# A graph network and expert FFN kernel: own rows added through the byte counts, and rows for the experts sent tile by tile

**Profiler page.** One profiled execution on the slowest core, in us unless ns is written; L12 is line 12 of the kernel. 1 busy time (PEld: TensorE's weight loads), 2 busy tenths in 40 slices (PEclk: granted clock), 3 DMA queues, 4 the chain that ended last, 5 costly groups with the idle time before them and its releaser, 6 DMA issues.

```text
span 2369.2 us, 40207 instructions
## 1 busy us (share of the span) xinstructions
PE 2197.8 (93%) x13600; PEld 1880.8 (79%) x13601; DVE 1257.1 (53%) x3027; ACT 1227.8 (52%) x2172; POOL 1150.7 (49%) x1033
## 2 busy tenths in 40 slices
PE   1689999999999999999997978899999999999997
PEld 1466666666668777777776878889999999999997
DVE  7686766777644333333334865554445554555443
ACT  2776666666634544444443744445544554544443
POOL 2627777777750277777771347661022332333222
PEclk9999999999999999999999989999999999999998
DMA  6368888888876688888887423320033333333222
GB/s 137 96 204 268 270 261 257 260 269 258 261 235 234 208 267 275 278 277 278 274 268 214 115 69 93 91 74 22 22 94 81 80 76 74 51 79 78 45 45 36
DMA packets 188525, 389.29 MB, mean 164 GB/s; under 512 B 30893, under 2 KB 114655, under 8 KB 187528
## 3 DMA queue, kind: packets, MB, share of 16 engines
q0 software_dynamic: 86560, 219.08, 34.1%
q1 hardware_dynamic: 75478, 137.24, 18.6%
q10 hardware_dynamic: 26386, 31.68, 4.2%
HBM read 276.40 MB, written 111.41 MB: 164 GB/s over the span
## 4 chain that ended last, share of the span: by engine, by line
PE 64%; POOL 5%; DVE 5%; DMA 4%; issue 4%; ACT 1%; DVEq 0%; ACTq 0%; SPq 0%; POOLq 0%
PE PS L1181 18%; PE PS L1367 13%; PE PS L1353 11%; PE PS L1197 5%; PE PS L1313 5%; POOL gathered_parts L717 4%; PE PS L1298 3%; DMA gathered_parts<-table,gnn 3%; PE PS L1117 2%; PE PS L1235 2%; PE PS L1244 2%; POOL slots L767 1%; DMA slots<-TMP,POS 1%; PE PS L1253 1%; PE PS L1336 1%
## 5 line engine op out<-in xcount | busy, mean ns | idle before, releaser
L717 POOL DMA_INDIRECT gathered_parts<-table,gnn x720 | 731.1, 1015 | 419.7 <-issue 176.7
L1181 PE MATMUL PS<-parts,counts 125*125 125x512 f32 x3000 | 909.8, 407 | 4.4 <-ACT counts L920 4.4
L1181 PEld LDWEIGHTS PS<-parts,counts 125*125 125x125 f32 x3000 | 544.5, 187 | 115.9 <-DVE parts L1545 2.8
L1619 DVE TENSOR_SCALAR slot_hot<-gnn 128x125 fp32r<-128x125 f32 x720 | 218.0, 305 | 386.7 <-PE PS L1197 385.5
L794 POOL DMA_INDIRECT out<-H,TOKEN x104 | 185.8, 1786 | 452.7 <-DVE TOKEN L1878 419.8
L1041 ACT ACTIVATE FT<-PS,B 128x256 f32<-128x256 f32 x416 | 174.5, 473 | 301.4 <-PE PS L1353 293.2
L885 ACT CAST staged_counts<-PS 128x500 uint8<-128x500 f32 (+1 forms) x390 | 241.0, 626 | 171.9 <-PE PS L1117 167.3
L1367 PE MATMUL PS<-weight,slot_gelu_parts 128*128 128x256 f32 x2496 | 313.3, 285 | 7.4 <-DVE slot_gelu_parts L1860 7.4
L1367 PEld LDWEIGHTS PS<-weight,slot_gelu_parts 128*128 128x128 f32 x2496 | 303.6, 191 | 9.3 <-DVE slot_gelu_parts L1860 9.3
L1353 PE MATMUL PS<-slot_feat_parts,weight 128*128 128x256 f32 x2496 | 308.2, 283 | 0.6 <-issue 0.6
L1353 PEld LDWEIGHTS PS<-slot_feat_parts,weight 128*128 128x128 f32 x2496 | 302.9, 190 | 1.1 <-issue 1.1
(11 more groups left out here) (231 smaller groups left out, 2443.4 us busy)
## 6 DMA issues: line engine op xcount, KB each, us to landing
kept_counts<-staged_counts SPq DMA_DIRECT2D x30, 781.2 KB, 5.4
table<-parts SPq DMA_DIRECT2D x50, 448.0 KB
slots<-gnn ACTq DMA_DIRECT2D x54, 265.0 KB, 5.2
H<-slots SPq DMA_DIRECT2D x51, 265.0 KB, 2.8
z<-gnn SPq DMA_DIRECT2D x100, 125.0 KB, 3.8
restaged_counts<-kept_counts SPq DMA_DIRECT2D x15, 781.2 KB, 6.5
staged_counts<-kept_counts SPq DMA_DIRECT2D x15, 781.2 KB, 6.6
gathered_parts<-table,gnn POOLq DMA_INDIRECT x720, 4.5
```

Of the source, the lines that this page charges most:

```text
L717: nc.gpsimd.indirect_dma_start(out=GATHERED[:, q % RING, s % PER, :].bitcast(F32), out_offset=None, in_=tables[layer], in_offset=bass.Indi ...
L1181: t = nc.tensor.matmul(sum_psum[0][i % 2], A32[0:NODE, h, :], H2[0:NODE, h, :], start=h == 0, stop=False)
L1619: v.tensor_scalar(HOT[:, n % HOTS, 0:NODE], IOTAN, DREL[:, s:s + 1], None, ALU.is_equal)\
```

**Old kernel.**

| What | Value |
|---|---|
| median of 3 runs | 2370.2 us |
| profiled execution, its own time | 2371.31 us |
| its span | 2369.2 us |
| TensorE matmul busy | 2197.8 us (93%) |
| VectorE busy | 1257.1 us (53%) |
| ScalarE busy | 1227.8 us (52%) |
| GpSimd busy | 1150.7 us (49%) |
| chain that ended last, share of TensorE | 64% |
| TensorE idle ahead of the shared FFN's second product (L1313) | 37.5 us |

**Reference program.**

```python
x = x + gnn(layernorm(x), edges)           # two layers
x = x + ffn(layernorm(x))

def gin_conv(x, src, dst, ...):
    agg = segment_sum(x[src], dst, num_segments=n)
    h = x + agg                            # each row is added to its sum once more
    h = relu(batchnorm(h @ W1 + b1, gamma, beta))
    return relu(h @ W2 + b2)

def ffn(x, ...):
    shared = gelu(x @ W1s + b1s) @ W2s + b2s
    topw, topi = top_k(softmax(x @ Wr), 2)
    ...                                    # topw scaled to sum 1, mask = topw at the experts chosen
    h = gelu(einsum('bsd,edf->bsef', x, W1p) + b1p)
    priv = einsum('bsef,efd->bsed', h, W2p) + b2p
    return shared + einsum('bsed,bse->bsd', priv, mask)
```

**Patch.** First, an identity in bytes (IDENT8) is made once. In layer 0 VectorE adds it to the staged byte counts of each dense tile, on the block of columns of the tile's own nodes, before the counts are spread or stored, so that the count of a row into itself is one higher in both layers. The identity matmul of each dense tile goes (60 in all), the sum is complete with the 50th matmul, and the slot tiles keep theirs. Second, `send` prepares one tile instead of four, and in the shared FFN each tile's send stands behind one of the four low parts of GELU instead of all four standing ahead of them.

```diff
+        IDENT8 = gnn_as("ident_counts", (128,), U8, 32)
...
                 def store_counts(tile):
                     sp.wait_ge(counts_kept, PAIRS * (tile + 1))
+                    sp.wait_ge(selves_added, tile + 1)
...
                     if layer == 0:
                         act.wait_ge(counts_kept, PAIRS * (tile + 1))
+                        act.wait_ge(selves_added, tile + 1)
...
                     t = nc.tensor.matmul(sum_psum[0][i % 2], A32[0:NODE, h, :], H2[0:NODE, h, :],
-                                         start=h == 0, stop=False)
+                                         start=h == 0, stop=h == TILES - 1)
                     if h % BH == BH - 1:
                         t.then_inc(applied, 1)
-                    if h == TILES - 1:
-                        nc.tensor.matmul(sum_psum[0][i % 2], IDENTR[0:NODE, 0:NODE], H2[0:NODE, i, :],
-                                         start=False, stop=True).then_inc(summed[0], 1)
...
+            link(v.tensor_copy(IDENT8[:, :], IDENT[:, :]))
...
                     dve.wait_ge(counts_kept, PAIRS * (tile + 1))
+                    dve.wait_ge(selves_added, tile + 1)
                     v.tensor_copy(A32[0:NODE, BH * b:BH * b + BH, :],
                                   staged_counts(layer, tile)[0:NODE, BH * b:BH * b + BH, :]).then_inc(laid_dve, 1)
+
+                def add_selves(tile):
+                    dve.wait_ge(counts_kept, PAIRS * (tile + 1))
+                    own = STAGED[tile % 2][0:NODE, tile, :]
+                    v.tensor_tensor(own, own, IDENT8[0:NODE, 0:NODE], ALU.add).then_inc(selves_added, 1)
...
                 def add_halves(side, n, layer=layer):
-                    dve.wait_ge(summed[side], TILES_OF[side] * layer + n + 1)
+                    if side == 0:
+                        dve.wait_ge(applied, blocks_applied(layer, n + 1, BLOCKS - 1))
+                    else:
+                        dve.wait_ge(summed_slots, SLOT_TILES * layer + n + 1)
...
+                if layer == 0:
+                    add_selves(0)
                 for b in DVE_BLOCKS[layer]:
                     lay_counts(0, b)
...
+                    if layer == 0:
+                        for tile in range(max(1, pairs_due(g - 3) // PAIRS), pairs_due(g - 2) // PAIRS):
+                            add_selves(tile)
...
-            def send(i, count):
-
-                for q in range(count):
-                    t = SEND * i + q
-                    wait_count(dve, scattered[q], 32 * i)
-                    v.tensor_scalar(SENDROW[q][:, 0:D].unsqueeze(1), X[:, ds(t, 1), :], MV[:, ds(t, 1), 0],
-                                    LN[:, 1, ds(t, 1)], ALU.subtract, ALU.mult).then_inc(send_ready, 1)
-                    v.tensor_copy(SENDROW[q][:, D:ROW].unsqueeze(1), TOKENS[:, ds(t, 1), :]).then_inc(send_ready, 1)
-                    v.tensor_copy(POS32[:, q, :].unsqueeze(2), POSI[:, :, ds(t, 1)]).then_inc(send_ready, 1)
-                dve.wait_ge(send_ready, 3 * (SEND * i + count))
+            def send(i, q):
+                t = SEND * i + q
+                wait_count(dve, scattered[q], 32 * i)
+                v.tensor_scalar(SENDROW[q][:, 0:D].unsqueeze(1), X[:, ds(t, 1), :], MV[:, ds(t, 1), 0],
+                                LN[:, 1, ds(t, 1)], ALU.subtract, ALU.mult).then_inc(send_ready, 1)
+                v.tensor_copy(SENDROW[q][:, D:ROW].unsqueeze(1), TOKENS[:, ds(t, 1), :]).then_inc(send_ready, 1)
+                v.tensor_copy(POS32[:, q, :].unsqueeze(2), POSI[:, :, ds(t, 1)]).then_inc(send_ready, 1)
 
             def shared_chunk(c, tiles=0):
-                if tiles:
-                    send(c - 1, tiles)
                 for j in range(NF // 2):
                     shared_gelu_low(c, j)
+                    if j < tiles:
+                        send(c - 1, j)
+                if tiles:
+                    dve.wait_ge(send_ready, 3 * (SEND * (c - 1) + tiles))
...
             feat_parts(2)
-            send(0, SEND)
+            for q in range(SEND):
+                send(0, q)
+            dve.wait_ge(send_ready, 3 * SEND)
```

More of the change, by code:

```diff
@@ L385, in build @@
         gathered = [[sem(f"gathered{l}_{r}") for r in range(RING)] for l in range(2)]
-        hot_ready, slot_used, windows_hot, built, counts_kept = map(
-            sem, ("hot_ready", "slot_used", "windows_hot", "built", "counts_kept"))
+        hot_ready, slot_used, windows_hot, built, counts_kept, selves_added = map(
+            sem, ("hot_ready", "slot_used", "windows_hot", "built", "counts_kept", "selves_added"))
         applied, laid_act, laid_dve = map(sem, ("applied", "laid_act", "laid_dve"))
         staged_moved = [sem(f"staged_moved{i}") for i in range(2)]
-        summed, sum_ready, sum_turned, z_kept, z_counted, z_out = map(
-            by_side, ("summed", "sum_ready", "sum_turned", "z_kept", "z_counted", "z_out"))
+        summed_slots = sem("summed_slots")
+        sum_ready, sum_turned, z_kept, z_counted, z_out = map(
+            by_side, ("sum_ready", "sum_turned", "z_kept", "z_counted", "z_out"))
         z_in = [sem(f"z_in{i}") for i in range(len(ZPIECE) - 1)]
@@ L1200, in add_slot @@
                         nc.tensor.matmul(sum_psum[1][j % 2], IDENTR[0:NODE, 0:NODE], H2[0:NODE, DENSE + j, :],
-                                         start=False, stop=True).then_inc(summed[1], 1)
+                                         start=False, stop=True).then_inc(summed_slots, 1)
                 turns = [TILES_OF[side] * layer for side in range(2)]
```

**Estimate beforehand.** The prediction took TensorE to bound the dense tiles' sums, and TensorE or GpSimd to limit a shared FFN chunk after the change. It summed 2370.2 - 22 - 21 = 2327 us, range 2315 to 2344 us.

**After the run.** Faster: a run takes 1.2% less time than it did.

The changed kernel takes 2340.7 us (median of 4 runs, 2337.2 to 2342.9) beside 2369.6 us for the kernel before (4 runs): a ratio of 0.9876, with a 95% interval of 0.9864 to 0.9887, or 28.9 us less. Its profiled execution took 2337.2 us, with a span of 2335.5 us, 33.7 us under the span before.

A forecast was written before the change was run, and what follows sets the result against it.

The forecast's parts named there:

- the second term: In the shared FFN, moving the sends saves 1.8 us in each of some 12 chunks, about 21 us.
- The first term: In the dense tiles' sums, taking 60 identity matmuls off TensorE gains about 22 us.
- 12.5 us a chunk: In the shared FFN, the predicted time of a chunk after the change, 1.8 us less than before.
- 11.7 us for TensorE's 96 matmuls: In the shared FFN, one possible limit of a chunk: 96 matmuls at 0.122 us each on TensorE.
- 12.0 us for GpSimd's eight scatters: In the shared FFN, the other possible limit of a chunk: eight scatters at 1.5 us each on GpSimd.
- a last send that delays the next chunk's features: In the shared FFN, the reason given for taking 12.5 us a chunk; no separate size.
- 60 identity matmuls are worth their 23.7 us: In the dense tiles' sums, the change takes 23.7 us off TensorE, with no idle time ahead of these matmuls.
- a little: In the sums, the gathers for the slot tiles may take back part of the 23.7 us, leaving about 22 us.
- this step: At the first dense tile, counts wait for one more step, the byte addition on VectorE; no size given.
- The strongest way to the other side: Sends' waits stop TensorE between low parts and all tiles' counts come late: some 10 us lost, 2380 us; slower, chance 0.02.

**Why the prediction was right, and where it was not.**

The forecast was 2327 us with a range of 2315 to 2344 us, from 22 us for the identity matmuls and 21 us for the sends. Measured were 2340.7 us, 28.9 us less than before and inside the range, but near its end and 14 us above the forecast. The direction and the size of the second term held, the latter in part by luck. The first term missed by most of its size.

**The main cause of the outcome is the place of the sends in the shared FFN,** that is, of VectorE's work on the rows that GpSimd scatters to the experts. With that part alone the kernel gained 20.4 us (2348.2 beside 2368.7 us). Before, VectorE prepared four tiles of rows ahead of the low parts of GELU, and the fourth waited for a scatter to land; TensorE stood idle for the low parts behind it, 33.2 us in all, 14.2 us after the change. The forecast of 12.5 us a chunk in place of 14.3 us met 12.60 us in the trace. Two things are in it. The idle time of TensorE in this stage fell from 38.0 to 19.8 us, and the same matmuls ran quicker, busy for 306.7 us in place of 311.2 us at a granted clock of 0.98 in place of 0.94 (1.00 and 0.91 in the middle of the chunks with sends). The prediction counted the period of the chunks, which holds both, and didn't name the clock.

**How the 12.5 us were put together held only in part.** The prediction took 11.7 us for TensorE's 96 matmuls, their busy time divided by their number, which leaves out the idle time between them. From start to start the chunks without sends take 12.25 us in both kernels, 0.42 us of it a wait for a low part. It took 12.0 us for GpSimd's eight scatters, which measure 12.4 us: close behind, but GpSimd waited 2.8 us for VectorE in 140 us, so it did not set the pace. And it took the rest for a last send that delays the next chunk's features, where TensorE's only wait for VectorE in these chunks is the one for low parts. The 0.35 us more of a chunk with sends come with its fourth low part, which now stands behind the third send. The sum of 21 us for some 12 chunks has luck in it too: the ten chunks from the fourth on went from 144.5 to 126.0 us, 18.5 us, the third alone gave 5.0 us, and the last twelve took 1.0 us back.

**That a late send can delay the next chunk's features** was seen when all four sends were put behind the low parts. The fourth send then waited for a landing, 2.85 us in the chunk shown, the features came late, and the stage took 341.8 us in place of 326.5 us. Between the low parts the fourth send starts early enough.

**The step that failed is that 60 identity matmuls are worth their 23.7 us, about 22 us after a small loss.** With the own rows through the byte counts alone, and the sends as before, the kernel gained 4.2 us (2364.5 beside 2368.7 us, ratio 0.998, 0.997 to 0.999). With the sends already moved it brought 7.5 us (2340.7 beside 2348.2 us). Three things made it small, and a trace shows each.

First, the size. The 0.395 us of such a matmul run from its start to its end, and the next has begun long before. What a removed matmul gives back is the distance between starts, as the changed kernel's TensorE timeline in layer 1 shows:

```profile
1028.02 1.09 PE L1185 MATMUL PS<-parts,counts 125*125 125x512 f32 x4
1028.95 0.39 PE L1198 MATMUL PS<-gathered_parts,slot_hot 128*125 128x512 f32 x1
```

Four matmuls of 512 columns start within 1028.95 - 1028.02 = 0.93 us, 0.233 us each. The Trainium skill, page "TensorE: Matmul & The Clock Gate", section "Back-to-back issue gap", says of this gap that it is what matters for sustained throughput; at 512 columns it gives about 131 ns for a sustained stream and 512 / 2.4 + 2.5 = 216 ns for an isolated matmul. The trace agrees that the gap is what counts, but not with the 131 ns: it has 233 ns in a sustained stream, nearer the isolated figure. By the measured gap 60 x 0.233 us are 14.0 us. In the row of the count matmuls the same can be seen without a timeline: 3000 at a mean of 0.407 us would be 1221 us, and the group was busy 909.8 us. In layer 0 the third to the twenty-ninth dense tile took 493.0 us before and 487.1 us after, 27 tiles with 0.22 us less each. All 30 come to 6.6 us of that layer's 9.3 us. The rest lies in the first two tiles, and most of it was there by chance: they took 42.5 us before, 39.4 us after, and 40.2 us with the sends changed alone.

Second, layer 1 does not end by TensorE. There GpSimd issues 360 gathers, one after another, as this view of the gathered tiles in the kernel after has them (shortest, median and longest in ns, first and last start):

```profile
L720 POOL DMA_INDIRECT gathered_parts<-table,gnn x360: 942/946/1004, 799.5 to 1249.0; - x180
```

That is 449.5 us for 359 steps, 1.252 us a step: 0.95 us busy and 0.3 us between. Before the change the steps ran from 808.1 to 1258.1 us, 450.0 us. The layer took 474.1 us before and 473.1 us after, and putting the 30 matmuls back cost 0.4 us, less than layer 1 differs between executions. With a third of the gathers left out it took 459.6 us, and there the same 30 matmuls cost 6.8 us. So the gathers hold layer 1, and what the matmuls gave was spent in waiting for gathered rows. The prediction allowed for "a little" given back and read this from TensorE's idle time, 4.4 us ahead of the count matmuls, where the gathers don't show; the row to read was GpSimd's, busy with gathers for 341.5 us and idle for "issue" another 95.1 us in that layer. The 9.0 us of waiting ahead of the slot matmuls are small because GpSimd and TensorE run at nearly the same pace: 13.5 us are all that the gathers cost.

Third, the byte addition of the first tile. The additions are cheap in themselves: 30 of them take 8.5 us in all, 0.285 us each. But VectorE reaches the first behind other work, ScalarE waits 2.63 us for it, and TensorE waits 4.9 us for the first tile's counts in all six kernels with the additions, where it waits 2.5 us in the two without. The prediction had named this step, without a size. As an estimate, 30 gaps of 0.233 us less these 2.4 us are 4.6 us, beside the 4.2 us measured for this part alone.

The strongest way to the other side, sends that stop TensorE several times in a chunk, didn't happen: the wait of 0.42 us for a low part is the same in chunks without sends, and the sends cost 0.35 us a chunk.

**What to carry to other kernels.**

A removed matmul is worth the distance between the starts of its neighbours, not its duration in the row, and nothing in a stage where another engine issues at the same pace: before counting on TensorE's work, multiply the other engine's count by its step, issue included, and compare with the length of the stage. The time of a stage's matmuls is read from start to start too, since busy time divided by their number leaves out the idle time. Work for a slow consumer behind a ring of buffers went best here between the steps of the critical chain, early enough for its landings; as a block it cost time both ahead of these steps and behind them. The first use of a value that is passed through one more engine can stop the rest, even where the later ones are hidden. Cut both traces at the first start of each group; a change of a few us in a stage is then seen, where totals of data-dependent kernels hide it.

**What the runs showed of the hardware.**

An indirect gather of 128 rows occupies GpSimd for 0.95 us and keeps it from the next for 1.25 us, while its rows land 4.4 us after its issue in the median; a scatter of 125 rows takes 1.18 to 1.69 us and 0.3 us between. The Trainium skill, page "Perfetto Trace Analysis", section "DMA Instruction — SWDGE (GPSIMD)", says that the end shown for such an instruction is the end of writing the descriptors and not of moving the data. The trace agrees, with 0.95 us beside 4.4 us.

The stage between the sums of layer 1 and the shared FFN is the same in all these kernels and took from 93.5 to 98.6 us. The windows of that stage, of the changed kernel and then of the one with the sends alone:

```profile
1268.00:1362.00 94.00, 83.69 (x502) 73.94 (x503) 69.93 (x228) 65.55 (x137) 18.18 (x18) 0.94 0.57 146
```

```profile
1278.00:1377.00 99.00, 88.20 (x501) 78.04 (x502) 70.48 (x228) 65.86 (x138) 17.68 (x18) 0.89 0.55 139
```

The same work, 502 and 501 matmuls, was 83.69 us busy at a granted clock of 0.94 and 88.20 us at 0.89. Over the eight profiled executions the stage is the longer the lower its clock, from 93.5 us at 0.96 to 98.6 us at 0.89. So this stage differs by 5 us between executions with the clock it is granted, and this stage is a part of why two parts of a change, measured alone, need not add up to the whole.
